# Deformable convolution and linear attention: straight code over eight images, and an output stage with pixels on the partitions

### What does this kernel compute?

```python
def _L1_conv_ref(x, g1, mem_kv, w_qkv, w_out, b_out, g2):
    xn = _rms_norm(x, g1)
    qkv = jnp.einsum('oc,bchw->bohw', w_qkv, xn)
    ...
    q = jax.nn.softmax(q, axis=-2) * scale
    k = jax.nn.softmax(k, axis=-1)
    context = jnp.einsum('bhdn,bhen->bhde', k, v)
    out = jnp.einsum('bhde,bhdn->bhen', context, q)
    o = jnp.einsum('oc,bchw->bohw', w_out, out) + b_out[None, :, None, None]
    return _rms_norm(o, g2)      # o / |o| over channels * g2 * 256 ** 0.5

x = x + _L0_conv_ref(_gn(x), ...)
x = x + _L1_conv_ref(_gn(x), ...)
```

### Which lines change?

The images follow each other in the program without a loop and without a branch; one flag over all images is read at the end, and if it is set, all images are computed again by the other path. The loops over chunks in the attention are written out as well. In the output stage the product has pixels on the partitions; the bias is added to `m2` (the softmaxed queries of a head add up to one, so a quarter of it goes to each head); ScalarE squares straight from PSUM with a sum along the row, takes the root and copies; TensorE multiplies by the diagonal, which scales and turns the block back to channels on partitions; VectorE multiplies by `g2` and adds to `x`.

```diff
 # every engine (here TensorE)
-        with pe.Fori(0, ni - 1) as i:
-            image(i, False)
-        image(ni - 1, True)
+        for i in range(ni):
+            macros(i)
+            layer1(i)
+        with pe.If(some_far(pe)):
+            with pe.Fori(0, ni) as k:
...
 # TensorE, macros (before: in the branch of image)
-                pe.wait_ge(s("o_copied"), i * NC + OPEN)
-                pe.wait_ge(s("o_sqrt"), i * NC + OPEN)
-                pe.wait_ge(s("o_scaled"), i * NC - 1 + 2)
+            pe.wait_ge(s("o_copied"), i * NC + OPEN)
+            pe.wait_ge(s("y_ready"), max(0, i * NC - 1) + OPEN)
...
 # all engines, the loops of square sums and of the context
-            with pe.Fori(0, NC // 2) as c:
+            for c in range(0, NC // 2):
...
 # VectorE, output stage
-            nc.vector.tensor_copy(m2, bank[6][:, 0:C]).then_inc(s("m2_ready"), 1)
+            nc.vector.scalar_tensor_tensor(m2, bout[:, :], 1.0 / HEADS, bank[6][:, 0:C], ALU.mult,
+                                           ALU.add).then_inc(s("m2_ready"), 1)
...
-                if n >= 2:
-                    m, at = n - 2, i * NC + n - 2
-                    a = an[m % 3]
-                    dve.wait_ge(s("rb_ready"), at + 1)
+                if n >= 1:
+                    m, at = n - 1, i * NC + n - 1
+                    dve.wait_ge(s("o_turned"), at + 1)
                     for h in range(NH):
-                        ins = nc.vector.tensor_tensor(a[:, h, :], a[:, h, :], bank[4 + 2 * (m % 2)][:, :], ALU.mult)
-                    ins.then_inc(s("o_scaled"), 1)
-                    dve.wait_ge(s("o_scaled"), at + 1 + 2)
-                    for h in range(NH):
-                        xs = x[:, h, m * CH:(m + 1) * CH]
-                        ins = nc.vector.scalar_tensor_tensor(xs, a[:, h, :], g2[:, h:h + 1], xs, ALU.mult, ALU.add)
+                        v = x[:, h, m * CH:(m + 1) * CH]
+                        ins = nc.vector.scalar_tensor_tensor(v, bank[4 + 2 * (m % 2) + h][:, :], g2[:, h:h + 1], v,
+                                                             ALU.mult, ALU.add)
                     ins.then_inc(s("y_ready"), 1)
...
 # ScalarE, output stage
-                    if n >= 3:
-                        act.wait_ge(s("y_ready"), at - 2 + OPEN)
-                    for h in range(NH):
-                        ins = nc.scalar.activation(an[n % 3][:, h, :], bank[2 * (n % 2) + h][:, :], ACT.Identity,
-                                                   bias=bout[:, h:h + 1])
...
-                    nc.scalar.activation(sq[n % 2], an[n % 3], ACT.Square).then_inc(s("osq_ready"), 1)
...
+                for t in range(4):
+                    ins = nc.scalar.activation(sq[n % 2][:, t // 2, t % 2 * C:(t % 2 + 1) * C],
+                                               bank[2 * (n % 2) + t // 2][:, t % 2 * C:(t % 2 + 1) * C], ACT.Square,
+                                               accum_out=c1[:, 6, cs.start + t:cs.start + t + 1])
+                ins.then_inc(s("o_squared"), 1)
+                act.wait_ge(s("o_squared"), at + 1)
+                nc.scalar.activation(c1[:, 3, cs], c1[:, 6, cs], ACT.Sqrt, scale=1.0 / C).then_inc(s("o_sqrt"), 1)
+                if n >= 3:
+                    act.wait_ge(s("o_turned"), at - 2)
+                for e in range(2):
+                    ins = nc.scalar.activation(an[n % 3][:, e, :], bank[2 * (n % 2) + e][:, :], ACT.Copy)
+                ins.then_inc(s("o_copied"), 1)
...
 # TensorE, output stage
-                    for h in range(NH):
-                        ins = mm(bank[2 * (n % 2) + h][:, :], m2[:, h * P:(h + 1) * P], q_soft[:, n * CH:(n + 1) * CH],
-                                 start=True, stop=True)
+                    for t in range(4):
+                        ins = mm(bank[2 * (n % 2) + t // 2][:, t % 2 * C:(t % 2 + 1) * C],
+                                 q_soft[:, n * CH + t * P:n * CH + (t + 1) * P], m2, start=True, stop=True)
                     ins.then_inc(s("o_psum"), 1)
...
-                    for t in range(4):
-                        for h in range(NH):
-                            ins = mm(bank[5 + 2 * (m % 2)][:, t:t + 1], sq[m % 2][:, h, t * P:(t + 1) * P],
-                                     ones32[:, 0:1], start=h == 0, stop=h == NH - 1)
-                    ins.then_inc(s("osum_ready"), 1)
...
+                    pe.wait_ge(s("o_copied"), at + 1 + OPEN)
                     pe.wait_ge(s("odiag_ready"), at + 1)
                     if m >= 2:
-                        pe.wait_ge(s("o_scaled"), at - 1 + 2)
-                    mm(bank[4 + 2 * (m % 2)][:, :], ones32[:, :], odiag[m % 2], start=True,
-                       stop=True).then_inc(s("rb_ready"), 1)
+                        pe.wait_ge(s("y_ready"), at - 1 + OPEN)
+                    for h in range(NH):
+                        for t in range(4):
+                            ins = mm(bank[4 + 2 * (m % 2) + h][:, t * P:(t + 1) * P],
+                                     an[m % 3][:, t // 2, t % 2 * C + h * P:t % 2 * C + (h + 1) * P],
+                                     odiag[m % 2][:, t * P:(t + 1) * P], start=True, stop=True)
+                    ins.then_inc(s("o_turned"), 1)
```

More of the change, by code:

```diff
@@ L367, in front @@
                         sp.wait_ge(s("st_done"), n * NC + c - 1)
+                        if n is not image:
+                            stand(sp)
                     sp.dma_start(xs[c % 2][:, :, 0:CH], rows(c * RC, (c + 1) * RC)).then_inc(s(f"xs_in{c % 2}"), 16)
@@ L393, in scratch_written, with front_alone @@
                 sp.wait_ge(s(f"xt_out{t}"), (n + 1) * (16 * NC) + OPEN)
-        def front_alone(n):
+        def front_alone(n, image):
             for g in range(front_end(ALONE) + 1):
-                front(n, g, ALONE)
+                front(n, image, g, ALONE)
             scratch_written(n)
-            for u in range(2):
-                source_tiles(n, 0, u)
+            stand(sp)
         sp.wait_ge(s("prepared"), 1)
         sp.wait_ge(s("zero_rows"), 16 * (ni + 1))
-        counts = path_counts(sp)
@@ L405, in _, with macros @@
-        front_alone(0)
+        front_alone(0, 0)
+        for u in range(2):
+            source_tiles(0, 0, u)
         for c in range(NC):
             load(0, c)
[L409 to L414, removed]
-                stand(sp)
+        def macros(i):
+            last = i == ni - 1
+            for g in range(NM * NJ + 1):
+                m, j = divmod(g, NJ)
+                for u, n in ((1, m), (0, m + 1)):
+                    if j == NT * (1 - u) and 1 <= n <= (NM - 1 if last else NM):
+                        sp.wait_ge(s("sampled"), (i * NM + n) * NJ + (u + 1) * NT)
+                        if n == NM:
+                            scratch_written(i + 1)
+                        source_tiles(i + n // NM, n % NM, u)
+                if not last:
+                    n = i + 1
+                    front(n, n, g, INLINE)
@@ new lines, in output @@
+        def output(i, image, c):
+            sp.wait_ge(s("y_ready"), i * NC + c + 1 + OPEN)
+            if i is not image:
+                stand(sp)
+            sp.dma_start(out[image].rearrange("h p n -> p h n")[:, :, c * CH:(c + 1) * CH],
+                         x[:, :, c * CH:(c + 1) * CH]).then_inc(s(f"y_out{c}"), 16)
+        for i in range(ni):
+            macros(i)
+            for c in range(NC + 1):
+                if c < NC:
+                    output(i, i, c)
+                if c >= 1 and i + 1 < ni:
+                    sp.wait_ge(s(f"y_out{c - 1}"), (i + 1) * 16)
+                    load(i + 1, c - 1)
@@ L416, in image @@
+        with sp.If(some_far(sp)):
+            with sp.Fori(0, ni) as k:
+                i = sp.snap(k + ni, min_val=ni, max_val=2 * ni)
+                front_alone(i, k)
+                for c in range(NC):
+                    sp.wait_ge(s(f"y_out{c}"), i * 16)
+                stand(sp)
+                for c in range(NC):
+                    load(k, c)
                 with sp.Fori(0, NM * NO) as g:
                     with sp.Fori(0, NB) as q:
-                        sp.wait_ge(s("far_used"), (far * (NM * NO) + g) * NB + q + OPEN)
@@ L451, in _ @@
-        image(ni - 1, True)
+                        sp.wait_ge(s("far_used"), (k * (NM * NO) + g) * NB + q + OPEN)
+                        sp.dma_start(xt[:, 0, 0, :], xtd[ds(k * XR + R + PR * q, PR), :, :]).then_inc(s("far_in"), 16)
+                for c in range(NC):
+                    output(i, k, c)
+            for c in range(NC):
+                sp.wait_ge(s(f"y_out{c}"), 2 * ni * 16)
         for c in range(NC):
@@ L487, in ones_of_v @@
             nc.gpsimd.memset(kv[:, :, 2 * HID:2 * HID + 1], 1.0).then_inc(s("v_ones"), 1)
-        far_over_all(0)
-        with pool.Fori(0, ni - 1) as i:
-            far_over_all(i + 1)
+        for i in range(ni):
+            if i == ni - 2:
+                far_over_all()
             ones_of_v(i)
-        ones_of_v(ni - 1)
```

(197 more changed lines are left out.)

198 lines of the change are left out of this document (58 added, 140 removed).

### What did one profiled run look like?

How to read it: one execution, slowest core, us unless ns; L and a number is a source line. 1 busy time by engine, 2 the same in 40 slices (tenths; PEclk the granted TensorE clock), 3 DMA queues, 4 the chain that set the end, 5 groups by cost and what they waited for, 6 DMA issues and landing times.

```text
span 4578.3 us, 99260 instructions
## 1 busy us (share of the span) xinstructions
PE 4010.6 (88%) x35185; PEld 3228.0 (71%) x35185; DVE 3047.2 (67%) x6014; ACT 2321.2 (51%) x4431; POOL 17.4 (0%) x28
## 2 busy tenths in 40 slices
PE   2599987999879998799888998889988899879988
PEld 1288764888658885687766787577875778659975
DVE  5577755777557764677656775577755777566746
ACT  0355554555445544455454554455544555445544
POOL 0000000000000000000000000000000000000000
PEclk7799987999889997899988998889987999889988
DMA  4343203332043320433204321143211422122210
GB/s 122 113 126 97 87 26 107 118 97 83 14 130 111 98 80 0 143 112 96 68 14 152 100 94 59 35 148 101 89 47 57 144 93 91 35 87 78 84 36 37
DMA packets 318964, 390.13 MB, mean 85 GB/s; under 512 B 20671, under 2 KB 251455, under 8 KB 318111
## 3 DMA queue, kind: packets, MB, share of 16 engines
q1 hardware_dynamic: 318394, 382.94, 26.5%
HBM read 313.98 MB, written 68.88 MB: 84 GB/s over the span
## 4 chain that ended last, share of the span: by engine, by line
PE 67%; DVE 16%; issue 7%; ACT 5%; DMA 3%; SPq 1%; DVEq 0%; ACTq 0%; POOL 0%
PE bank L1364 26%; PE bank L1354 13%; PE bank L1479 8%; PE bank L1282 5%; PE bank L1293 2%; PE bank L1325 2%; PE bank L1317 2%; PE bank L1496 2%; PE bank L1453 2%; DVE x L829 2%; DVE x L980 2%; DVE work L975 2%; ACT work L1193 1%; PE bank L1267 1%; DVE work L760 1%
## 5 line engine op out<-in xcount | busy, mean ns | idle before, releaser
L1364 PE MATMUL bank<-work,wt 128*128 128x256 f16 x13824 | 1725.4, 272 | 36.7 <-DVE x L829 36.5
L1364 PEld LDWEIGHTS bank<-work,wt 128*128 128x128 f16 x13824 | 1326.4, 97 | 174.6 <-DVE x L829 44.8
L760 DVE TENSOR_TENSOR work<-bank,work 128x360 f16<-128x360 f32 (+1 forms) x1536 | 848.3, 553 | 386.1 <-ACT work L1067 380.8
L1067 ACT ACTIVATE work<-bank 128x360 f16<-128x360 f32 (+1 forms) x1536 | 747.0, 487 | 571.1 <-PE bank L1354 548.3
L1354 PE MATMUL bank<-work 128*128 128x180 f16 (+1 forms) x9216 | 1017.5, 249 | 18.4 <-DMA work<-xt_scratch 16.4
L1354 PEld LDWEIGHTS bank<-work 128*128 128x128 f16 x9216 | 793.3, 99 | 94.3 <-issue 57.8
L727 DVE SCALAR_TENSOR_TENSOR work<-work,bank 128x512 f32<-128x512 f32 (+1 forms) x640 | 402.1, 628 | 316.4 <-ACT work L1039 314.1
L1046 ACT ACTIVATE work<-work 128x512 f16<-128x512 f32 (+1 forms) x640 | 376.0, 587 | 418.6 <-DVE work L727 407.6
L1039 ACT ACTIVATE work<-bank,small 128x512 f32<-128x512 f32 (+1 forms) x640 | 409.3, 640 | 286.2 <-PE bank L1317 244.7
L735 DVE SCALAR_TENSOR_TENSOR work<-work 128x512 f16<-128x512 f32 (+1 forms) x640 | 406.9, 636 | 77.6 <-ACT work L1046 73.7
L1479 PE MATMUL bank<-wqkvt,work 128*128 128x384 f32 x1024 | 358.4, 507 | 4.4 <-ACT c L1151 4.0
(11 more groups left out here) (163 smaller groups left out, 3546.0 us busy)
## 6 DMA issues: line engine op xcount, KB each, us to landing
work<-xt_scratch SPq DMA_DIRECT2D x1536, 128.0 KB
work<-in_x_dram SPq DMA_DIRECT2D x64, 512.0 KB, 4.0
xt_scratch<-work SPq DMA_DIRECT2D x128, 256.0 KB, 3.2
x<-in_x_dram SPq DMA_DIRECT2D x64, 512.0 KB, 4.4
out_dram<-x SPq DMA_DIRECT2D x64, 512.0 KB, 3.0
work<-in_x_dram SPq DMA_DIRECT2D x48, 640.0 KB, 4.7
work<-in_x_dram SPq DMA_DIRECT2D x16, 576.0 KB, 4.4
x<-in_L_conv_w_conv_dram SPq DMA_DIRECT2D x1, 2304.0 KB, 10.9
```

The costliest lines, as they stand in the source:

```text
L760: nc.vector.tensor_tensor(lo, src, hi, ALU.subtract).then_inc(s("s_lo"), 1)
L1067: nc.scalar.activation(hi, src, ACT.Copy).then_inc(s("s_hi"), 1)
L1364: ins = mm(bank[BANK_O][:, oh * MP:(oh + 1) * MP].rearrange("p (u n) -> p u n", u=MB), wt[:, k * NH + half, a, oh * P:(oh + 1) * P], S[par ...
```

### What were the times without the change?

| | before |
|---|---|
| median of three executions | 4577.4 us (4568.11 to 4577.78) |
| profiled execution, its own time | 4580.07 us |
| its span in the trace | 4578.3 us |
| TensorE matmul busy | 4010.6 us (88%) |
| TensorE weight loads busy | 3228.0 us (71%) |
| VectorE busy | 3047.2 us (67%) |
| ScalarE busy | 2321.2 us (51%) |

### What did the forecast say?

The prediction took a ScalarE-VectorE round trip to bound the old output stage and TensorE the new one; stage 108, boundaries 56 and loops 28 us sum to 192, and 4577 - 192 = 4385 us, range 4325 to 4440.

### Did it help?

The kernel now needs 4.5% less time.

The changed kernel takes 4366.8 us (median of four, 4361.84 to 4369.66) against 4573.9 us of the kernel before in the same comparison: ratio 0.9547, interval 0.9531 to 0.9564. That is 207 us less, inside the forecast range of 4325 to 4440 us, 18 us under the forecast. The profiled spans are 4578.3 and 4363.6 us, 214.7 us apart.

A forecast was written before the change was run, and what follows sets the result against it.

The forecast's parts named there:

- no engine but a round trip set the pace of the old stage: Old output stage, 54.50 us with no engine full: ScalarE waits for the chunk VectorE last wrote, 6.8 us per chunk.
- the new stage would be bound by TensorE: New output stage: TensorE-bound chunk of 4.45 us, stage 41 us with filling and draining, 108 us less over eight images.
- the boundary's idle time was the jump back: Between images: TensorE's 10.01 us idling is the branch back; straight code saves 8 us, seven times, 56 us.
- the two written-out loops and what goes with them give 28 us: Square-sum and context loops ahead of the output stage: 3.5 us less per image, 28 us in all.
- The way to no gain: Output stage: TensorE at 1.2 GHz throughout makes it 65 us, time about 4585 us; chance of slower 0.03.
- the other two terms: Image boundaries, 56 us, and the two chunk loops, 28 us: together 84 us of the forecast gain.

### Why was the prediction right, and where its terms were off?

The forecast was 4385 us; the median is 4366.8 us, 207 us less than before, in the direction and the range forecast. The main cause is the output stage: from the last write of `m2` to the last add, eight stages took 442.4 us before and 295.9 us after, 146.5 of the 214.7 us between the profiled spans. There a chunk of the old stage waited 6.54 us for a round trip across ScalarE and VectorE; in the new one TensorE sets the pace at 3.51 us. With the new stage alone, branches kept, the kernel was 152 us faster than before; with straight code alone, the old stage kept, 63 us.

- **That no engine but a round trip set the pace of the old stage: right, and shown.** A chunk took 6.54 us, because ScalarE's copy waited for an add of VectorE that stood behind another chunk's work; it took as long where the granted clock was 1.00 as where it was 0.76. One more buffer for the copy, with the old work, took the chunk to 4.36 us and the kernel from 4576.0 to 4482.5 us. So 92 of the 146.5 us of the stages are to be had without the pixel-major product. The new work is worth the rest, 54 us, as much as TensorE's share of a chunk falling from 4.36 to 3.51 us gives over 64 chunks. With a wait of that kind put back into the new stage the chunk took 4.56 us with the same work, and the kernel 4398.1 us.
- **That the new stage would be bound by TensorE: right; what was put on top of its work was mis-sized.** The forecast took 33.6 us a stage for TensorE's two jobs, the product with `m2` and the turn (4.2 us a chunk), added 2 us of hand-overs and 5 us for filling and draining, and put the stage at 41 us, 108 us less in all. By the same kind of rows the two took 33.6 us a stage (135.0 + 133.9 us over eight, rows below), but the stages took 34.7 to 38.1 us, 37.0 on average: 3.4 us on top instead of 7.4, since the hand-overs are hidden behind TensorE's work. That the 33.6 us came out is luck in part. They were priced at the granted clock of 0.80 throughout; two stages had 1.00 throughout and took 34.7 us (30.8 us for the two jobs), and in six the first 11 us showed 0.65 to 0.69, and 1.00 only after that. Why the old stage showed 0.80 stays open: with one more buffer it rose, but with the wait put back into the new stage TensorE stopped in every held chunk and was granted 1.00 even so. The forecast had also read one image of 54.5 us; two of the eight took 57.8, which is another 6 us of the 38 between 108 and 146.5.
- **That the boundary's idle time was the jump back: it went as forecast, but the jump is not shown to be its cause, and the sum was too large.** The forecast was 8 us at each of seven boundaries. At an image's end TensorE idled 10.0 us before its next matmul, which came 6.6 us after the last add; in straight code it comes 1.6 us before it. That is the 8 us forecast. But straight code drops the loop and the branch on the flag together, and ahead of the first image, where nothing jumps back, TensorE idled 10.3 us as well, 7.9 of them after the flag was written. The loop over seven images jumps back six times, not seven: at the last boundary, where the program falls through to the last image's copy of the code, the kernel before started 0.2 us after the last add. And the next image soon stops again, because its input rows are loaded by a queue that first stores the finished image and loads into its place: VectorE's idle time for that load grew from 29.8 to 54.0 us in all. The six gaps from the last add to the next statistics shrank by 37.4 us, not by six times 8.
- **That the two written-out loops and what goes with them give 28 us: too much.** From the last matmul of the group norm to the write of `m2`, a stretch that holds both loops, the eight images took 759.2 us before and 744.2 us after, 15.0 us less. Most of the square sums' time is TensorE at clock 0.50 and its waits for VectorE, and these stayed (61.7 us of idling after 69.1). Another 9 us went ahead of that stretch in the first image, which the forecast had not counted: there the old kernel read and branched on its first flag.
- **The way to no gain did not come about.** TensorE did not fall to 1.2 GHz through the stage. By the forecast's own terms that way ends at 4577 us and not at the 4585 stated: the 84 us that it takes in the stages are just the 84 us of the other two terms.

So the errors cancelled in part: the stage gave 38 us more than forecast, the rest some 16 us less (84 forecast, 68 between the spans). To that extent it is luck that the total came within 18 us. The medians of the two parts, 152 and 63 us, add up to 215 us against 209 together, a difference no larger than that between executions of one kernel (8 us for the changed one). In the profiled executions it is 18 us (157.5 and 75.4 against 214.7). There the eight new stages took 278.8 us with the loops and branches kept, at a granted clock of 1.00 throughout, and 295.9 us in straight code, where six of them began at 0.65 to 0.69; and in straight code the six gaps were 66.4 us with the new stage, 58.5 with the old one. Why the clock differs was not tried.

These are rows of the groups over the whole kernel, before and then after, for the first matmul of a sampling step's coefficients and for the statistics, and after them the turn and the product of the new stage (busy us, mean ns, idle before and its releaser). The 75.7 us that were "issue", at eight places, are gone from the first; the wait for the load has grown in the second.

```profile
L1317 PE MATMUL bank<-dxw,pick_x 128*128 128x256 f16 x1152 | 236.4, 279 | 81.4 <-issue 75.7
...
L623 DVE BATCH_NORM_STATS2 stats<-work 128x6 f32<-128x512 f32 x128 | 81.8, 681 | 29.8 <-DMA work<-in_x_dram 29.8
```

```profile
L1312 PE MATMUL bank<-dxw,pick_x 128*128 128x256 f16 x1152 | 233.1, 275 | 8.0 <-ACT work L1039 8.0
...
L628 DVE BATCH_NORM_STATS2 stats<-work 128x6 f32<-128x512 f32 x128 | 81.8, 681 | 54.0 <-DMA work<-in_x_dram 54.0
...
L1527 PE MATMUL bank<-work 128*128 128x128 f32 x1024 | 135.0, 289 | 30.7 <-DVE work L961 18.9 <-ACT work L1188 11.9
L1515 PE MATMUL bank<-work 128*128 128x256 f32 x512 | 133.9, 412 | 4.1 <-DVE work L943 4.1
```

### What carries over to other kernels?

When a pipelined stage is slower per step than its busiest engine, follow the chain of waits through one step and add the pieces up: if they make the period, it is a lap, and one more buffer may break it before any work is rewritten (here 93 us of 4576). When pricing the stage after such a repair, count hand-overs that lie beside the busiest engine's work as nothing, and don't carry over the old stage's mean clock: here 0.80 became 1.00 in the middle of the stage, but not at the start of six stages in eight. And when straight code lets an engine start the next unit earlier, look at the first load that this unit waits for: it may stand in a queue behind the old unit's stores.

### What did the hardware show that was not expected?

The same branch cost TensorE very different pauses. In the kernel before, every image begins with reading a flag and branching over the code of the other path. Where the loop jumped back, the next matmul came 6.4 to 7.4 us after the last add; at the last boundary, where the program fell through, 0.2 us after it (timeline of the kernel before, the last boundary):

```profile
4099.15 1.42 DVE L980 SCALAR_TENSOR_TENSOR x<-work,g,x 128x512 f32<-128x512 f32 x2
...
4100.74 0.61 PE L1317 MATMUL bank<-dxw,pick_x 128*128 128x256 f16 x2 [3.54 <-issue]
```

That points to the jump back, but the first image speaks against it: nothing jumps back there, and TensorE's first matmul came 7.9 us after the flag had been written (same timeline, first image):

```profile
213.94 0.15 DVE L719 TENSOR_SCALAR far_flag<-far_red 128x1 int32<-128x1 f32 x1
...
222.00 0.61 PE L1317 MATMUL bank<-dxw,pick_x 128*128 128x256 f16 x2 [10.27 <-issue]
```

Another reading was not tried either: in the last image's copy the code that is branched over is shorter, since it has no next image to prepare.

The Trainium skill, in "Runtime: NRT & Kernel Launch", section "Instruction fetch mechanics", says that instructions are fetched ahead in sequence and that a taken branch to a target outside the pages held has to wait for a fetch. The traces agree in that the idling of 9.8 to 10.8 us at seven places and 3.5 us at the eighth went with the loop and the branches; that it was the fetch, and why the eighth is shorter, was not tried by itself.

The granted clock at the start of the new stage varied without a visible reason. With the context products before it written out, six stages showed 0.65 to 0.69 over their first 11.1 us and two showed 1.00; with these products in a loop, all eight showed 1.00. Just before the stage of one image, TensorE was busy 13.4 of 18.2 us in the first kernel and 13.2 of 17.9 us in the second, at granted clocks of 0.76 and 0.71; the stage then began at 0.69 and at 1.00. The cause stays open.
